# Cell outputs of all batches made two at a time ahead of the routing loop, with two lags less in the loop

### Which function is being tuned?

```python
x = x + L0_attn(layernorm(x))                 # softmax attention
# gated cell over the batches, then an output for each of them
c_final = scan(step, c0, xn2)                 # xn2 = layernorm(x)
h = tanh(einsum('tbi,oi->tbo', xn2, wo) + c_final @ uo.T + bo)
x = x + h
# linear attention on the third norm
q, k, v = split(layernorm(x) @ w_qkv.T)       # with rotary tables on q and k
q_feat = elu(rope(q) * scale) + 1;  k_feat = elu(rope(k)) + 1
out = (q_feat @ (k_feat.T @ v)) / max(q_feat @ k_feat.sum(), 1e-6)
x = x + out @ w_out.T
# experts on the fourth norm
xt = layernorm(x)
w, idx = top_k(softmax(xt @ Wr + br), 2);  w = w / sum(w)
x = x + xt + sum_k w[k] * (gelu(xt @ W1[idx[k]] + b1) @ W2[idx[k]] + b2)
```

### What does the change do?

The cell outputs are no longer made in the loop. Eight groups of two batches each are summed into a PSUM bank of 512 columns in token layout (the bias comes in as a bf16 product, so that no transposition back is needed), taken through the tanh by one activation, and added to `X` by one operation. Groups 0 to 2 come ahead of the loop, group 3 in its iteration 0, groups 4 and 5 in iteration 1 and groups 6 and 7 in iteration 2. The roots of the third norm are taken for one, two, two and three groups at once; those of the fourth norm stay in the loop, with two columns where there were four. Every other stage of the loop keeps its place among the others and moves two iterations up (`active(n, 5)` is now `active(n, 3)`, and so on), which the cut below leaves out. The bias is split and the weight `uoh` halved at the end of the first part, and the loads of the expert weights are issued earlier.

```diff
+                if at(n, B + 2):
+                    w = t["w2"]
+                    sp.wait_ge(w["bo_split"].sem, w["bo_split"].at(0))
+                    for i in range(PARTS):
+                        sp.dma_start(w["bop"][i:i + 1, :], w["bo_parts"][:, i, :]).then_inc(w["bo_in"].sem, 16)
...
+            def output_bias():
+
+                w = t["w2"]
+                steps, bo_row, parts, rest = w["bo_split"], w["bo"][:, :], w["bo_parts"], w["bo_rest"][:, :]
+                pool.wait_ge(w["loaded"].sem, w["loaded"].at(0))
+                pool.memset(w["bop"][:, :].bitcast(F32), 0.0).then_inc(steps.sem, 1)
+                pool.tensor_copy(parts[:, 0, :], bo_row).then_inc(steps.sem, 1)
+                pool.wait_ge(steps.sem, steps.at(0, 2))
+                pool.tensor_tensor(rest, bo_row, parts[:, 0, :], ALU.subtract).then_inc(steps.sem, 1)
+                pool.wait_ge(steps.sem, steps.at(0, 3))
+                pool.tensor_copy(parts[:, 1, :], rest).then_inc(steps.sem, 1)
+                pool.wait_ge(steps.sem, steps.at(0, 4))
+                pool.tensor_tensor(rest, rest, parts[:, 1, :], ALU.subtract).then_inc(steps.sem, 1)
+                pool.wait_ge(steps.sem, steps.at(0, 5))
+                pool.tensor_copy(parts[:, 2, :], rest).then_inc(steps.sem, 1)
...
+                    if s == 4 and at(n, B + 2):
+                        w = t["w2"]
+                        dve.wait_ge(w["loaded"].sem, w["loaded"].at(0))
+                        dve.tensor_scalar(w["uoh"][:, :], w["uo"][:, :], 0.5, None, ALU.mult).then_inc(w["uoh_set"].sem, 1)
...
+CELLS_IN = {0: (3,), 1: (4, 5), 2: (6, 7)}
+CELL_ROOTS = ((0,), (1, 2), (3, 4), (5, 6, 7))
+ROOTS_IN = {0: (1,), 1: (2,), 3: (3,)}
+ROOT_OF = [next(k for k, groups in enumerate(CELL_ROOTS) if b // 2 in groups) for b in range(B)]
...
+            def root_power(b):
+
+                if not active(b, 0):
+                    return
+                q = b % PAIR
+                pool.wait_ge(st4.sem, st4.at(b))
+                if nm4.due(b - PAIR):
+                    pool.wait_ge(nm4.sem, nm4.at(b - PAIR))
+                steady(pool, t)
+                pool.tensor_scalar(root4[q][:, 3, :], mv4[q][:, :, 1], EPS, None, ALU.add).then_inc(power4.sem, 1)
+                pool.wait_ge(power4.sem, power4.at(b, 1))
+                pool.tensor_tensor(root4[q][:, 0, :], root4[q][:, 3, :], t["power"][:, 0:TT], ALU.pow).then_inc(power4.sem, 1)
+
+            def cell_root_power(k):
+                groups = CELL_ROOTS[k]
+                cols = slice(4 * groups[0], 4 * groups[-1] + 4)
+                pool.wait_ge(st3.sem, st3.at(groups[-1]))
+                steady(pool, t)
+                pool.tensor_scalar(root3[:, 3, cols], mv3[:, cols, 1], EPS, None, ALU.add).then_inc(power3.sem, 1)
+                pool.wait_ge(power3.sem, power3.at(k, 1))
+                pool.tensor_tensor(root3[:, 0, cols], root3[:, 3, cols], t["power"][:, 0:4 * len(groups)], ALU.pow).then_inc(power3.sem, 1)
...
-            def root_power(m, q):
-
-                if not (active(m, 0) or active(m, 3)):
-                    return
-                if active(m, 0):
-                    pool.wait_ge(st3.sem, st3.at(m))
-                if active(m, 3):
-                    pool.wait_ge(st4.sem, st4.at(m - 3))
-                if active(m, PAIR):
-                    pool.wait_ge(nm3.sem, nm3.at(m - PAIR))
-                if active(m, 3 + PAIR):
-                    pool.wait_ge(nm4.sem, nm4.at(m - 3 - PAIR))
-                steady(pool, t)
-                pool.tensor_scalar(root[q][:, 3, :], mv[q][:, :, 1], EPS, None, ALU.add).then_inc(power_s.sem, 1)
-                pool.wait_ge(power_s.sem, power_s.at(m, 1))
-                pool.tensor_tensor(root[q][:, 0, :], root[q][:, 3, :], t["power"][:, :], ALU.pow).then_inc(power_s.sem, 1)
...
+                root_power(n - 1)
...
+                for k in ROOTS_IN.get(n, ()):
+                    cell_root_power(k)
+
+            pipeline(pool, iteration, 3)
...
+            def cell_root(k):
+
+                groups = CELL_ROOTS[k]
+                cols = slice(4 * groups[0], 4 * groups[-1] + 4)
+                for step in range(4):
+                    newton(*(root3[:, j, cols] for j in range(4)), mv3[:, cols, 0], power3, root3_s, k, step)
+
+            def cells_added(g):
+
+                rows = slice(4 * g, 4 * g + 4)
+                dve.wait_ge(h_s.sem, h_s.at(g))
+                dve.tensor_tensor(X[:, rows, :], h[g % PAIR][:, :, :], X[:, rows, :], ALU.add).then_inc(x2_s.sem, 1)
+                dve.wait_ge(x2_s.sem, x2_s.at(g))
+                for i in range(4):
+                    dve.bn_stats(stats3[g % PAIR][:, i, :], X[:, 4 * g + i, :]).then_inc(st3.sem, 1)
+                for i in range(4):
+                    dve.wait_ge(st3.sem, st3.at(g, 1 + i))
+                    dve.bn_aggr(mv3[:, 4 * g + i, :], stats3[g % PAIR][:, i, :]).then_inc(st3.sem, 1)
...
-                    dve.wait_ge(hT_p.sem, hT_p.at(b))
-                    dve.tensor_tensor(X[:, bass.ds(2 * b, 2), :], p_h[:, 0:S].rearrange("p (i d) -> p i d", i=TT), X[:, bass.ds(2 * b, 2), :], ALU.add)\
-                        .then_inc(x2_s.sem, 1)
...
-                if active(n, 0):
-                    b = n
-                    dve.wait_ge(x2_s.sem, x2_s.at(b))
-                    steady(dve, t)
-                    for i in range(TT):
-                        dve.bn_stats(stats3[r][:, i, :], X[:, 2 * b + i, :]).then_inc(st3.sem, 1)
-                    dve.wait_ge(st3.sem, st3.at(b, 2))
-                    if nw.due(b - PAIR):
-                        dve.wait_ge(nw.sem, nw.at(b - PAIR))
-                    steady(dve, t)
-                    for i in range(TT):
-                        dve.bn_aggr(mv[r][:, i, :], stats3[r][:, i, :]).then_inc(st3.sem, 1)
...
+                for g in CELLS_IN.get(n, ()):
+                    cells_added(g)
...
+                for k in ROOTS_IN.get(n, ()):
+                    cell_root(k)
+
+            cells_added(0)
+            cells_added(1)
+            cell_root(0)
+            cells_added(2)
+            pipeline(dve, iteration, 3)
...
+                    act.wait_ge(root3_s.sem, root3_s.at(ROOT_OF[b]))
+                    act.wait_ge(x2_s.sem, x2_s.at(b // 2))
                     if x3T_p.due(b - PAIR):
                         act.wait_ge(x3T_p.sem, x3T_p.at(b - PAIR))
                     for i in range(TT):
-                        act.activation(xn3[r][:, i, :], X[:, 2 * b + i, :], ACT.Identity, bias=root[r][:, 2, i:i + 1],
-                                       scale=root[r][:, 0, i:i + 1]).then_inc(nm3.sem, 1)
-                if active(n, 0):
-                    b = n
-                    act.wait_ge(z_p.sem, z_p.at(b))
-                    if hT_p.due(b - PAIR):
-                        act.wait_ge(hT_p.sem, hT_p.at(b - PAIR))
-                    act.activation(hT[r][:, :], p_h[:, 0:S], ACT.Tanh, bias=w["bo"][:, 0:1]).then_inc(h_s.sem, 1)
+                        act.activation(xn3[r][:, i, :], X[:, 2 * b + i, :], ACT.Identity, bias=root3[:, 2, 2 * b + i:2 * b + i + 1],
+                                       scale=root3[:, 0, 2 * b + i:2 * b + i + 1]).then_inc(nm3.sem, 1)
+                for g in CELLS_IN.get(n, ()):
+                    cells_out(g)
...
+            def cells_out(g):
+
+                act.wait_ge(z_p.sem, z_p.at(g))
+                if x2_s.due(g - PAIR):
+                    act.wait_ge(x2_s.sem, x2_s.at(g - PAIR))
+                act.activation(h[g % PAIR][:, :, :].rearrange("p i d -> p (i d)"), p_cells[g % PAIR][:, :], ACT.Tanh).then_inc(h_s.sem, 1)
+
+            for g in range(3):
+                cells_out(g)
+            pipeline(act, iteration, 4)
...
-                if active(n, 1):
-                    b = n - 1
-                    pe.wait_ge(h_s.sem, h_s.at(b))
-                    turn(p_h, hT[o][:, :].rearrange("p (i d) -> p i d", i=TT)).then_inc(hT_p.sem, 1)
...
-                if active(n, 0):
-                    b = n
-                    if x2_s.due(b - 1):
-                        pe.wait_ge(x2_s.sem, x2_s.at(b - 1))
-                    pe.matmul(p_h[:, 0:S], w["wo"][:, :], XN2T[:, b, :], start=True, stop=False)
-                    if at(b, 0):
-                        pe.wait_ge(mv_set.sem, 1)
-                    pe.matmul(p_h[:, 0:S], uoh[:, :], state[:, :], start=False, stop=True).then_inc(z_p.sem, 1)
+                for g in CELLS_IN.get(n, ()):
+                    cells_summed(g)
...
+            def cells_summed(g):
+
+                if h_s.due(g - PAIR):
+                    pe.wait_ge(h_s.sem, h_s.at(g - PAIR))
+                for j in range(4):
+                    dst, cols = p_cells[g % PAIR][:, j * P:(j + 1) * P], slice(j % TT * P, (j % TT + 1) * P)
+                    pe.matmul(dst, w["ones16"][:, :], w["bop"][:, :], start=True, stop=False)
+                    pe.matmul(dst, XN2T[:, 2 * g + j // TT, cols], w["wo"][:, :], start=False, stop=False)
```

(149 more changed lines are left out.)

159 lines of the change are left out of this document (73 added, 86 removed).

### Where does the old version spend its time?

The page is one execution under the profiler, slowest core; times in us unless marked ns, Lnnn a source line. Parts: engine busy times, 40 slices in busy tenths (PEclk is TensorE's granted clock), DMA queues, the critical chain, the costliest instruction groups (busy, mean ns, idle before and its releaser), DMA issues. The chain is left out here.

```text
span 656.6 us, 14629 instructions
## 1 busy us (share of the span) xinstructions
PE 500.6 (76%) x4142; PEld 331.1 (50%) x4142; DVE 421.0 (64%) x1182; ACT 346.5 (53%) x749; POOL 385.2 (59%) x675
## 2 busy tenths in 40 slices
PE   1468889999999999987678788876447877696820
PEld 0224455555555554444445455554347776685820
DVE  6376978888888888723278899987461342333306
ACT  1016767777777776673246676665213443442500
POOL 4564777777777775334413777777742656566550
PEclk9999999999999999998799999987559998889865
DMA  2578444434434433000250111111133222222119
GB/s 64 147 177 196 104 132 107 102 100 100 99 99 100 101 101 100 4 5 1 79 184 5 34 34 33 34 34 34 33 94 76 78 78 77 70 80 68 50 47 347
DMA packets 66416, 55.97 MB, mean 85 GB/s; under 512 B 8477, under 2 KB 59826, under 8 KB 66354
## 3 DMA queue, kind: packets, MB, share of 16 engines
q1 hardware_dynamic: 58466, 45.12, 26.1%
q0 software_dynamic: 4608, 8.47, 3.9%
q10 hardware_dynamic: 3280, 1.65, 0.9%
HBM read 30.53 MB, written 25.71 MB: 86 GB/s over the span
## 5 line engine op out<-in xcount | busy, mean ns | idle before, releaser
L420 DVE TENSOR_REDUCE negmax<-p_dve 128x4 f32<-128x1024 f32 x128 | 156.0, 1221 | 47.0 <-PE p_dve L623 45.3
L519 ACT ACTIVATE probs<-p_exp 128x1024 f32<-128x1024 f32 x128 | 130.7, 1021 | 28.5 <-PE p_exp L597 28.0
L1588 POOL DMA_INDIRECT back<-XN2T,rows x80 | 80.7, 1009 | 68.8 <-DVE XN2T L1650 44.7
L1052 POOL DMA_INDIRECT disp<-pay,pos x64 | 66.7, 1042 | 31.8 <-issue 15.4
L614 PE MATMUL p_out<-probs,V 128*32 128x256 f32 x1024 | 75.2, 388 | 0.0
L1678 ACT ACTIVATE hid<-p_qkv,own 128x128 f32<-128x128 f32 x160 | 45.7, 373 | 39.5 <-PE p_qkv L1718 22.5
L623 PE MATMUL p_dve<-KS,QS 61*128 61x256 bf16 x512 | 52.6, 288 | 10.5 <-DVE negmax L420 9.1
L597 PE MATMUL p_exp<-QS,KS 64*128 64x256 bf16 x512 | 50.8, 277 | 9.1 <-ACT probs L519 5.2
L1718 PE MATMUL p_qkv<-XN2T,own 128*128 128x128 f32 x320 | 46.7, 293 | 9.5 <-ACT XN2T L1668 6.8
L1718 PEld LDWEIGHTS p_qkv<-XN2T,own 128*128 128x128 f32 x320 | 42.2, 205 | 12.3 <-ACT XN2T L1668 8.9
L1642 DVE COPY own<-expert 128x578 f32 x80 | 34.6, 475 | 11.1 <-issue 11.0
(11 more groups left out here) (251 smaller groups left out, 1243.5 us busy)
## 6 DMA issues: line engine op xcount, KB each, us to landing
scratch<-part SPq DMA_DIRECT2D x32, 192.0 KB, 2.1
KS<-scratch SPq DMA_DIRECT2D x32, 192.0 KB, 3.2
QS<-scratch SPq DMA_DIRECT2D x32, 192.0 KB, 4.4
rows<-disp SPq DMA_DIRECT2D x80, 65.0 KB
scratch<-part SPq DMA_DIRECT2D x32, 128.0 KB, 1.9
own<-back SPq DMA_DIRECT2D x8, 512.0 KB, 6.5
expert<-in_W_dram SPq DMA_DIRECT2D x1, 2064.0 KB, 8.9
scratch<-part SPq DMA_DIRECT2D x32, 64.0 KB, 1.9
```

Of the source, the lines that this page charges most:

```text
L420: dve.tensor_reduce(negmax[q][:, i, :, 2 * hp:2 * hp + 2], p_dve[buf][:, :].rearrange("p (v w k) -> p v w k", v=HALF, k=S), AX.X, ALU.max, ...
L519: act.activation(probs[s % 4][:, :, :, :].rearrange("p v w q -> p (v w q)"), p_exp[:, :], ACT.Exp)\
L1052: pool.indirect_dma_start(out=disp, out_offset=bass.IndirectOffsetOnAxis(ap=pos[q][:, i, k:k + 1], axis=0), in_=pay[q][:, k, i, :], in_off ...
L1588: pool.indirect_dma_start(out=back, out_offset=bass.IndirectOffsetOnAxis(ap=rows[r][:, h, D + 1:ROW].bitcast(U32), axis=0), in_=y[r][:, h, :],
```

### What were the times without the change?

| | |
|---|---|
| time, median of 3 runs | 662.86 us (661.43 to 663.8) |
| time of the profiled execution | 659.6 us |
| its span | 656.6 us |
| busy: PE / VectorE (DVE) / ScalarE (ACT) / GpSimd (POOL) | 76% / 64% / 53% / 59% of the span |

### What was predicted before the run?

The prediction took GpSimd to set the pace of the routing loop. From 662.9 us it added 8.7 for the larger fill and took off 6.5 in the loop, about 665 us, between 659.5 and 669.5.

### What happened to the run time?

The edit cost 3.0% of the run time.

The changed kernel takes 680.91 us (median of 9 runs, 679.3 to 685.96) against 662.56 us (10 runs) for the kernel before on the same chips: the ratio is 1.0295, 95% interval 1.0266 to 1.0323 (the two medians alone give 1.028). It is slower by 18 us, or by 19.5 going by the ratio; 665 was forecast.

A forecast was written before the change was run, and what follows sets the result against it.

The forecast's parts named there:

- The loop gives 6.5 us: Routing loop: 4.5 us less from GpSimd's shorter power over some 14 iterations, perhaps 2 us more from the first batches.
- The fill costs 8 to 9 us more: Before the first scatter: ten more batches of adds and statistics on VectorE, partly in its idle time; 8.7 us summed.
- GpSimd sets the pace of the loop: Middle of the loop: 8.19 us between first scatters, GpSimd idle only 0.77 us; two power columns fewer save about 0.33 us.
- Strongest way to the other side: Loop: VectorE sets the pace, giving about 1.1 us in each of 12 iterations, 13 us; faster by over 0.3%: chance 0.26.
- the forecast's ways: Whole kernel's time: faster by over 0.3% chance 0.26, within 0.3% chance 0.32, slower by over 0.3% chance 0.42.

The follow-up runs named there:

- second comparison: Repeat of the kernel with only the bulk powers moved ahead of GpSimd's other work, against the changed kernel, beside the spread-groups kernel: 677.73 us, ratio 1.017 to the kernel before.

### Why was the prediction wrong?

The forecast was 665 us: 8.7 us more for a larger fill, 6.5 us less in the loop. The measured time is 680.9 us beside 662.6 before. The main cause is a wait that the forecast had put at nothing: VectorE stood idle for 11 us behind powers that GpSimd had to make for it, which is worth 8 to 12 of the 18 us. Next to it, the loop did not become shorter at all.

- *What was not in the sum: VectorE stops behind the bulk powers.* This is the main cause. The forecast counted the roots of the third norm as operations that VectorE and GpSimd have time for, and not where they stand in either program. On GpSimd they come after the power that waits for VectorE's last operation (iteration 1) or after four stores (iteration 3); VectorE meets them at the end of the same iteration and stood idle for 3.20 and 7.76 us, 11 us together. With nothing but those powers moved ahead on GpSimd, VectorE no longer waited for any of them, and the kernel took 670.3 us where the changed kernel takes 680.9, or 1.2% more than the kernel before instead of 2.95%. In a second comparison it took 1.7% more. So the stops are worth 8 to 12 us of the 18 (4 to 18 by the intervals of the two comparisons).
- *The loop gives 6.5 us.* This step failed too, by about 10 us in the traces. The loop, first to last store, was 128.4 us before and 132.1 us with the stops removed. The power of two columns is 0.32 us cheaper than that of four, and the iterations of 7.78 and 7.84 us show that gain; most iterations took 8.1 to 9.5 us. The forecast had read a loop in which GpSimd is full as one in which the other engines' delays stay hidden, but VectorE had little room. Where a first store waits for positions, it starts 1.03 us after the start of the operation that makes them (456.90 after 455.87 in the changed kernel). Before, the positions of batch 5 were made at 398.31 and the first store started at 399.44, so they came 0.1 us early, and so they did in nine of the sixteen batches. GpSimd's operation on the statistics of the fourth norm starts 0.44 us after their last step on VectorE where it waits (446.92 after 446.48 with the stops removed), and by that measure they too came no more than 0.13 us early in most iterations. With the 0.32 us gone from GpSimd and VectorE not earlier, GpSimd waits: with the stops removed 7.7 us in nine waits for those statistics over the loop, where it was 0.8 us in one, and up to 2.2 us at a time for positions.
- *Why VectorE is later* is known only in part. It waits for TensorE's products, and TensorE's granted clock over the same thirteen iterations was 0.76 in the changed kernel and 0.77 with the stops removed, where it was 0.88 before; a projection product took 844 ns on average in 60 us of the changed kernel instead of 556. But with two useless products added to each iteration the clock was 0.89 again and the thirteen iterations took 111.3 us, against 111.8 without them and 109.0 before. The added products delayed others, though (VectorE waited 4.0 us for the router's rank products where it was 0.3), so the lower clock is neither shown to be the cause nor ruled out. Another candidate was not tried: there are only two payload buffers, so that a late store delays ScalarE's next write of that buffer.
- *The fill costs 8 to 9 us more, since the adds and statistics of all sixteen batches come ahead of the first scatter.* It holds nearly. In the changed kernel the first store came 12.2 us later, counted from the start of the second part, with the stop of 3.20 us among them. With the stops taken away by GpSimd's order alone it came 9.6 us later (49.1 instead of 39.5), and with ten batches ahead of it instead of sixteen 4.0 us later.
- *GpSimd sets the pace of the loop, 8.19 us, idle only for 0.77 us ahead of the first store.* It holds for the middle of the loop before, though GpSimd also pauses 0.20 and twice 0.30 us ahead of the other three stores, which changes nothing in the sum. In the changed kernel only three of thirteen iterations go at the pace that GpSimd would set, under 7.9 us. A bulk power put among the stores lengthened the iterations that got it to 10 and 11 us.
- *Strongest way to the other side: VectorE sets the pace, 658 to 659 us.* It did not come about. VectorE had 4.4 us of 48 less to do, and the loop became longer.

That the kernel would become slower was the likelier of the forecast's ways, and the larger fill is a real reason for it; most of the 18 us has the other cause.

On the clock, the Trainium skill, "TensorE: Matmul & The Clock Gate", Part 1, says that the array runs at 1.2 or 2.4 GHz according to how busy it has been. The traces agree: with 469 matmul instructions in the thirteen iterations the granted clock was 0.88, with 425 it was 0.77, and with the useless products added to the latter, 477 of them, it was 0.89. With the useless products the kernel took 672.2 us against 670.3 without them. How much of the 8 to 11 us that are left without the stops is the larger fill and how much the loop is known from the traces alone (9.6 and 3.6 us in one of them, while the part behind the last store varied between 169 and 175 us from trace to trace).

On the bulk powers, the Trainium skill, "Perfetto Trace Analysis", section Optimizing Scalar/DVE Operations, says of ScalarE and VectorE that grouping operations can help where the engine is saturated, and that one which is not saturated but causes bubbles on others may do better with its instructions broken up. For a power on GpSimd the traces agree with the gain of grouping: two columns took 0.72 us, four 1.04, eight 1.67 and twelve 2.30, so twelve at once are cheaper than six times two. They do not bear out the second half here: with the power of twelve left whole and only moved ahead, the stop of 7.76 us was gone, so the place was the fault and not the size.

### What carries over to other kernels?

When work is bundled and moved from one place of an in-order pipeline to another, write down for each bundle which instruction stands in front of it on the engine that makes it, and what that one waits for; a bundle that is not needed for six iterations can still stop the engine that asks for it now. Moving work off an engine into a fill pays only if that engine sets the pace of the loop; where another one does, as GpSimd did here, the fill gets longer (9.6 us) and the loop gets idle time. Before counting on a gain at the engine that sets the pace, look how early its inputs are: here they came 0.1 us early, where a gain of 0.32 us was counted on. And look at TensorE's granted clock after taking work from TensorE (0.88 to 0.76 here), over the whole loop and not in one stretch of it.

### What did the runs show of the hardware?

The indirect stores have a rhythm of their own in all traces: mostly 0.96 to 1.1 us each, a few up to 1.6 us, with 0.30 us between two, and 0.77 us after GpSimd's last own operation before the first of a batch. From the end of a batch's last store to ScalarE's next write of that buffer 1.39 us went by where ScalarE stood waiting for it (463.69 to 465.08 us before). The power costs about 0.4 us and 0.16 us per column (0.72 us for two, 2.30 us for twelve; one of twelve took 2.56 us). And a tenth fewer matmul instructions, 426 instead of 469 in thirteen iterations of the loop, went with a fall of the granted clock from 0.88 to 0.76, although TensorE's busy time was 83.3 us where it was 80.4.
